# First sets, adapter ranks and the change of halves put in another order

**Profiler page.** The page is one execution under the profiler, slowest core; times in us unless marked ns, Lnnn a source line. Parts: engine busy times, 40 slices in busy tenths (PEclk is TensorE's granted clock), DMA queues, the critical chain, the costliest instruction groups (busy, mean ns, idle before and its releaser), DMA issues.

```text
span 2437.7 us, 41433 instructions
## 1 busy us (share of the span) xinstructions
PE 2383.9 (98%) x16350; PEld 2000.0 (82%) x16350; DVE 1422.3 (58%) x2047; ACT 1125.5 (46%) x1925; POOL 724.3 (30%) x785
## 2 busy tenths in 40 slices
PE   7999999999999999899999999999999899999998
PEld 6887888888888887788878888888887788888887
DVE  4555555656555558655555555565655555555557
ACT  4545555555445454545454555454554322222223
POOL 5323232323333223222232333232234421111111
PEclk9999999999999999999999999999999999999999
DMA  3211111111211122211111111111114222211122
GB/s 131 87 38 55 51 50 47 46 55 38 64 57 46 47 71 90 81 46 54 39 55 46 54 48 47 55 38 55 55 49 147 63 70 61 57 55 56 52 70 78
DMA packets 98216, 146.39 MB, mean 60 GB/s; under 512 B 6768, under 2 KB 76272, under 8 KB 97136
## 3 DMA queue, kind: packets, MB, share of 16 engines
q1 hardware_dynamic: 90096, 119.93, 15.0%
q0 software_dynamic: 7936, 23.86, 3.3%
HBM read 135.38 MB, written 8.39 MB: 59 GB/s over the span
## 4 chain that ended last, share of the span: by engine, by line
PE 52%; DVE 5%; ACT 2%; issue 2%; DMA 0%; DVEq 0%; ACTq 0%; POOLq 0%
PE bank L379 16%; PE bank L381 15%; PE bank L380 15%; PE bank L743 2%; DVE s_lo L1352 1%; PE bank L857 1%; PE bank L729 1%; PE bank L975 1%; PE bank L973 1%; DVE t L1401 0%; ACT snap L1029 0%; DVE tg L1379 0%; DVE vt L1379 0%; PE bank L830 0%; PE bank L955 0%
## 5 line engine op out<-in xcount | busy, mean ns | idle before, releaser
L379 PE MATMUL bank<-t_hi,s_hi 128*128 128x512 f32 x1330 | 540.9, 407 | 19.7 <-DVE tg L1379 6.8
L381 PE MATMUL bank<-t_hi,s_lo 128*128 128x512 f32 x1330 | 521.8, 392 | 0.0
L380 PE MATMUL bank<-t_lo,s_hi 128*128 128x512 f32 x1330 | 521.1, 392 | 0.0
L1029 ACT ACTIVATE snap<-bank 128x512 f32<-128x512 f32 x381 | 227.3, 597 | 309.6 <-PE bank L381 309.5
L1352 DVE TENSOR_TENSOR s_lo<-raw,s_hi 128x512 fp32r<-128x512 f32 x381 | 325.7, 866 | 73.7 <-ACT s_hi L1011 72.8
L525 POOL TENSOR_TENSOR sq_acc<-sq_acc,sq 128x512 f32<-128x512 f32 x124 | 166.3, 1342 | 545.0 <-ACT sq L1049 545.0
L1419 DVE TENSOR_TENSOR acc<-acc,bank 128x512 f32<-128x512 f32 x240 | 164.7, 686 | 280.3 <-PE bank L381 280.2
L379 PEld LDWEIGHTS bank<-t_hi,s_hi 128*128 128x128 f32 x1330 | 250.8, 189 | 90.7 <-issue 21.1
L509 POOL TENSOR_TENSOR raw<-raw 128x256 f32<-128x256 f32 x127 | 98.2, 773 | 683.4 <-DMA raw<-set_w_dram 683.4
L381 PEld LDWEIGHTS bank<-t_hi,s_lo 128*128 128x128 f32 x1330 | 250.3, 188 | 54.3
L380 PEld LDWEIGHTS bank<-t_lo,s_hi 128*128 128x128 f32 x1330 | 250.9, 189 | 45.6 <-issue 0.2
(11 more groups left out here) (152 smaller groups left out, 4370.9 us busy)
## 6 DMA issues: line engine op xcount, KB each, us to landing
raw<-set_w_dram SPq DMA_DIRECT2D x127, 512.0 KB, 3.9
raw_o<-out_w_dram SPq DMA_DIRECT2D x32, 512.0 KB, 4.4
fraw<-ffn_w_dram SPq DMA_DIRECT2D x33, 256.0 KB, 2.7
mb<-misc_dram SPq DMA_DIRECT2D x32, 129.0 KB, 4.2
acc<-x_tok_dram SPq DMA_DIRECT2D x4, 1024.0 KB, 6.0
xst<-x_t_dram SPq DMA_DIRECT2D x4, 1024.0 KB, 11.7
out_dram<-res SPq DMA_DIRECT2D x16, 256.0 KB, 2.0
h_spill_dram<-hst SPq DMA_DIRECT2D x4, 512.0 KB, 4.0
```

The lines of the kernel that those rows point to most:

```text
L379: pe.matmul(dst, w_h, x_h, start=first, stop=False, skip_group_check=open_bank)
L380: pe.matmul(dst, w_h, x_l, start=False, stop=False, skip_group_check=open_bank)
L381: return pe.matmul(dst, w_l, x_h, start=False, stop=last, skip_group_check=open_bank)
L1029: act.activation(snap[:, i, :], bank_of(n, "bcb"[i])[:, :], ACT.Copy).then_inc(snapped, 1)
```

**Starting point.**

- median of three runs: 2438.41 us
- the profiled execution: 2439.5 us, its span 2437.7 us
- TensorE matmul busy: 2383.9 us (98%), 16350 instructions
- VectorE, ScalarE, GpSimd busy: 1422.3, 1125.5, 724.3 us (58%, 46%, 30%)
- mean granted TensorE clock: 0.996
- first sets: 0 to 110 us
- change of halves: about 935 to 1010 us
- adapter ranks: about 1860 to 1940 us

**Computes.**

```python
h = einsum('bct,bcd->bdt', x, cond_w[condition])       # 64 sequences x 32 x 512
qkv = silu(h @ qkv_w.T)                                # 32 heads of 128: q, k, v
scores = einsum('bhnd,bhmd->bhnm', q, k) * diag_decay  # one block of 32: causal, no state carried
o = einsum('bhnm,bhmd->bhnd', scores, v)
o = norm_w * o * rsqrt(mean(o * o) + eps)
x = x + (sigmoid(h @ gate_w.T) * o) @ out_w.T
gate = x @ W_gate.T + 0.5 * (x @ A_gate[l].T) @ B_gate[l].T    # up likewise; l = adapter of the sequence
act = silu(gate) * up
down = act @ W_down.T + 0.5 * (act @ A_down[l].T) @ B_down[l].T
x = x + down @ (alpha * sign(W)).T + bias
```

**Patch.** The loads of sets 1 and 2 wait for the last gather of the first half's mixing matrices rather than the fifth. Weight groups 1 and 2 of set 2 are split inside `first_set`. The last four output projections of the first half leave `tail(0)` for set 65. At set 64 the sums and residues of the new inputs are interleaved with only the four adds that are left, and the joins come ahead of some weight residues; root, scaling and the sum with x are put at other sets. Gathers 5 and 6 get rows of their own (`ag_more`) and are issued earlier, and transpose 4 moves into `tail(1)`. The output weights of even pairs are split at the end of the set on VectorE and later in it on ScalarE; in sets G01 the second join comes ahead of the gate product.

```diff
@@ outs_at
+    if n == SETS + V0:
+        return PAIRS // 2 - 1, 1
     return None
@@ ag_at
-            return ag[:, g, :] if g < 4 else ag_late[:, :]
+            if g < 4:
+                return ag[:, g, :]
+            return [ag_late[:, :], ag_more[:, 0, HALF:TOK], ag_more[:, 1, HALF:TOK], ag_late[:, :]][g - 4]
@@ at_banks
-            return banks[0:2] if g < 4 else banks[6:8]
+            return banks[0:2] if g < 4 else banks[4:6] if g == 4 else banks[6:8]
@@ sync
-            sp.wait_ge(ld_gath[TPC], 16)
+            sp.wait_ge(ld_gath[2 * TPC - 1], 16)
             load_raw(1)
             load_raw(2)
...
+                if w == SETS + 4:
                     sp.wait_ge(out_done, KH * PAIRS)
                     for c in range(CPH):
                         sp.dma_start(xst[:, c, :], x_t[:, c, :]).then_inc(ld_xt[c], 16)
@@ gpsimd
-                if g >= 5:
-                    pool.wait_ge(at_done, g)
+                if g == NG - 1:
+                    pool.wait_ge(at_done, 5)
...
             gather_a(4)
             pool.wait_ge(sq_added, UNITS)
             pool.wait_ge(go_done, UNITS)
+            gather_a(5)
+            gather_a(6)
...
             next_lora(0, 2)
-            gather_a(5)
-            gather_a(6)
+            gather_a(7)
             split_x1(2)
-            gather_a(7)
             split_x1(3)
@@ tensor, tail
-                for k in range(KH):
-                    project_out(pair, 1, k)
+                if half == 1:
+                    for k in range(KH):
+                        project_out(pair, 1, k)
...
                     rank(3)
+                    pe.wait_ge(ms_done, NC)
+                    transpose_a(4)
@@ tensor, after the second unit
             pe.wait_ge(f_acc, KH)
-            transpose_a(4)
             for g in range(4, NG):
@@ scalar, gate_hi
-                    act.wait_ge(x1_done, 2 * CPH)
+                    act.wait_ge(x1_done, 2)
@@ scalar, first_set
                 left_hi(2, 0)
                 right_hi(0, P6)
+                left_hi(2, 1)
                 right_hi(0, P2)
                 form_first(0)
                 right_hi(0, P7)
+                left_hi(2, 2)
@@ scalar, one_set
                 mixed_out(n, 1)
...
-                if n % 8 == Q0 and n > Q0:
-                    out_hi(n // 8 * 2)
...
                 prepare(n, "d")
-                if n == SETS + V1:
+                if n % 8 == Q0 and n > Q0:
+                    out_hi(n // 8 * 2)
+                if n == SETS + Q0:
                     root(0)
@@ scalar, after both halves
             root(1)
+            copy_at(4)
             funit(0, 0)
             funit(0, 1)
-            copy_at(4)
@@ vector, first_set
                 right_lo(0, P6)
+                left_lo(2, 1)
                 right_lo(0, P2)
                 right_sum(0, 2)
                 right_lo(0, P7)
+                left_lo(2, 2)
@@ vector, one_set
                 if n == SETS:
                     pair = PAIRS // 2 - 1
                     add_out(pair, 0, 0)
+                    right_sum(1, 1)
                     add_out(pair, 0, 1)
-                    right_sum(1, 1)
                     add_out(pair, 0, 2)
                     right_lo(1, P6)
+                    right_sum(1, 2)
                     add_out(pair, 0, 3)
                     right_lo(1, P2)
-                    add_out(pair, 1, 0)
-                    right_sum(1, 2)
-                    add_out(pair, 1, 1)
+                    right_sum(1, 3)
                     right_lo(1, P7)
-                    add_out(pair, 1, 2)
                     right_lo(1, P3)
-                    right_sum(1, 3)
-                    add_out(pair, 1, 3)
+                    prepare(n, "a")
+                    prepare(n, "b")
                     right_lo(1, P4)
+                    join(n, 0)
+                    join(n, 1)
+                    prepare(n, "c")
+                    prepare(n, "e")
+                    join(n, 2)
+                    return
...
-                if n == SETS + Q0:
+                if n == SETS + V0:
+                    mean(0, bank_s)
+                if n == SETS + Q1:
                     scale_o(1, 0)
-                    scale_o(1, 1)
...
-                if n % 8 == Q0 and n > Q0:
-                    out_lo(n // 8 * 2)
...
+                if n % 8 == G01:
+                    join(n, 1)
                 if h is not None:
                     gate_value(2 * h)
-                join(n, 1)
+                if n % 8 != G01:
+                    join(n, 1)
...
+                if n % 8 == Q0 and n > Q0:
+                    out_lo(n // 8 * 2)
                 if n == SETS + V0:
                     mean(1, bank_o)
-                if n == SETS + V1:
+                if n == SETS + Q0:
                     scale_o(0, 0)
                     scale_o(0, 1)
                     add_x(0, 0)
                     add_x(0, 1)
@@ vector, tail
                 add_out(pair - 1, 1, 0)
+                if half == 0:
+                    right_lo(1, P5)
```

More of the change, by code:

```diff
@@ L249, in build @@
         rk_lo = sb("rk_lo", [P, 2, TOK], F32R)
+        more_scope = ExitStack()
+        ag_more = sb("ag_more", [P, 2, TOK], F32, more_scope)
+        more_scope.close()
         rk_hi = sb("rk_hi", [P, 2, TOK], F32R)
@@ L334, in build @@
         ones_set = sem("ones_set")
-        ld_ag = [sem(f"ld_ag{n}") for n in range(5)]
+        ld_ag = [sem(f"ld_ag{n}") for n in range(NG)]
         ridx_done, rk_hi_done, rk_lo_done = sem("ridx_done"), sem("rk_hi_done"), sem("rk_lo_done")
@@ L546, in gather_a @@
             def gather_a(g):
-                if g >= 5:
-                    pool.wait_ge(at_done, g)
+                if g == NG - 1:
+                    pool.wait_ge(at_done, 5)
                 pool.indirect_dma_start(ag_at(g), None, a_w,
                                         bass.IndirectOffsetOnAxis(ap=aidx[:, g:g + 1], axis=0)
-                                        ).then_inc(ld_ag[min(g, 4)], 16)
+                                        ).then_inc(ld_ag[g], 16)
             def gather_lora(slot, par, c):
@@ L836, in transpose_a @@
                     pe.wait_ge(ld_late, 48)
-                pe.wait_ge(ld_ag[min(g, 4)], 16 * max(g - 3, 1))
+                pe.wait_ge(ld_ag[g], 16)
                 wait(pe, at_copied, 2 * g)
@@ L908, in downs @@
                             pe.wait_ge(fl_done, FP * bf + FP)
+                        if isinstance(u, int) and u == 1 and n == 0:
+                            pe.wait_ge(at_copied, 10)
                         wait(pe, f_acc, g - 3)
@@ L1084, in prepare @@
                 for w, g, at in LEFT[n % 8]:
-                    if at[0] == slot and n + w < NSETS:
+                    if at[0] == slot and 2 < n + w < NSETS:
                         left_hi(n + w, g)
@@ L1155, in one_set @@
                     right_hi(1, P4)
-                    prepare(n, "a")
-                    prepare(n, "b")
                 mixed_out(n, 2)
@@ L1167, in one_set @@
                     gate_hi(2 * h)
-                if n == SETS - 1:
-                    right_hi(1, P5)
                 form(n, 1)
@@ L1173, in one_set @@
                 form(n, 3)
+                if n == SETS - 1:
+                    right_hi(1, P5)
                 if n == Q0:
@@ L1222, in ranks_hi @@
                 act.wait_ge(rank_masked, GPC * (c + 1))
+                if c == 2:
+                    act.wait_ge(at_done, 7)
                 act.activation(rk_hi[:, :, ck(c)], rk[:, :, ck(c)], ACT.Copy).then_inc(rk_hi_done, 1)
@@ L1406, in gate_lo @@
                 dve.wait_ge(goh_done, u + 1)
+                if h // 2 == PAIRS // 2:
+                    dve.wait_ge(x1_done, 2 * CPH)
                 dve.tensor_tensor(go_lo[:, h % 2, c, :], t1[:, :], go_hi[:, h % 2, c, :].bitcast(F32),
@@ L1448, in prepare @@
                 for w, g, at in LEFT[n % 8]:
-                    if at[1] == slot and n + w < NSETS:
+                    if at[1] == slot and 2 < n + w < NSETS:
                         left_lo(n + w, g)
@@ L1512, in one_set @@
                 prepare(n, "a")
-                if n == SETS + Q0:
+                if n == SETS + V0:
+                    mean(0, bank_s)
+                if n == SETS + Q1:
                     scale_o(1, 0)
-                    scale_o(1, 1)
-                if n == SETS - 1:
-                    right_lo(1, P1)
-                    right_sum(1, 0)
                 added(n, P5)
                 prepare(n, "b")
-                if n % 8 == Q0 and n > Q0:
-                    out_lo(n // 8 * 2)
+                if n == SETS + Q1:
+                    scale_o(1, 1)
                 if n % 8 == V0 and n % SETS > 8:
@@ L1537, in one_set @@
                 added(n, P7)
+                if n == SETS - 1:
+                    right_lo(1, P1)
+                if n == SETS + Q1:
+                    add_x(1, 0)
+                    add_x(1, 1)
                 if h is not None:
@@ L1541, in one_set @@
```

(5 more changed lines are left out.)

**Outcome.** New time over old: 0.9958, so close to no change.

The changed kernel takes 2429.33 us, the median of six runs (2428.86 to 2431.79); the kernel before took 2439.52 us beside it. The ratio is 0.9958 (95% interval 0.9948 to 0.9969): faster by about 10 us, half of what was forecast, and just outside the range. The execution that was profiled is the longest of the six, 2431.79 us.

What follows compares the result with a forecast made beforehand. TensorE, busy 98% of the span, was taken as the bound, so reordering returns only idle and low-clock time. Gains of 5 + 9 + 6 = 20 us gave 2418 us, range 2409 to 2429.

Steps and rivals of the forecast that it cites:

- the first sets: Start of the kernel: residues placed before five conversions remove most of TensorE's 4.55 us wait and half-speed matmuls; 5 us gained.
- the adapter ranks: Early adapter rows: waits of 4.84 and 1.25 us for gathered rows and some 2 us of low clock nearly all go; 9 us.
- the change of halves: Two to three sets behind the switch to the second half: spreading normalisation returns most waiting; net 6 us gained.
- the groups of eight sets: Output weights split later and one join moved before a gate product, once in eight sets: little idle to win, counted nothing.
- strongest way to be slower: Uncovered conversions drop the clock when halves change; later output weights add 1 us waits in 14 groups of eight sets: 2445 us.
- The bringing forward of the mixing: Early in the kernel: weights loaded behind the gathers bring mixing forward 1 to 2 us, perhaps handed back as later weight sums.
- The two waits that the forecast meant to return: TensorE waits of 1.84 and 4.57 us, two to three sets after halves change; spreading normalisation should return most.
- the 3 us feared: New waiting before moved projections are made up: 5.5 us of TensorE cover leaves the tail, VectorE's chain loses 2.7 us.

**Why the forecast had the direction and twice the gain.**

The forecast was 20 us from three stages: 5 at the first sets, 9 at the adapter ranks, 6 at the change of halves, and nothing from the groups of eight sets. The kernel gained 10 us, and the cause that carries most of it is in the term set to nothing.

**What made the kernel faster.** Splitting the output weights of even pairs later is the largest part. ScalarE's 1.35 us on them no longer stand ahead of the copy of a product bank that TensorE's next product needs. With that one order put back, the changed kernel took 2438.84 us against 2440.2 of the kernel before beside it (0.9995), and each group of eight sets took 113.9 us instead of 113.28: 0.62 us in each of 15 sets, 9.3 us. The forecast took the groups as having little idle to win, on the premise that reordering can only return idle time and time at the lower clock. The named waits there are indeed short, as two lines of the kernel before show (a join, and that copy):

```profile
146.75 0.50 PE L379 MATMUL bank<-t_hi,s_hi 128*128 128x512 f32 x1 [0.33 <-DVE tg L1379]
...
186.94 0.47 PE L379 MATMUL bank<-t_hi,s_hi 128*128 128x512 f32 x1 [0.24 <-ACT snap L1029]
```

But a named wait is less than what the engine loses there. Product by product, with the weights split early TensorE falls behind the changed kernel by 0.49 us where its idle column says 0.23, and by another 0.14 us two products on, at one that waits for the join behind that copy and where the column says nothing. The forecast's strongest way to be slower had even priced the later split at a wait of 1 us more in each group; it took 0.62 us off.

**The join ahead of the gate product costs.** It was counted as nothing. It removes a wait of 0.33 us per group, and lengthens that for the next set's weight residue from 0.14 to 1.02 us. With the join alone put back, the groups fell from 113.28 to 113.01 us and the kernel to 2424.15 us. The fall of the groups explains 14 times 0.27, 3.8 us of some 5; the rest is within what the executions vary by (at the mixing of set 2, four profiles of the same code lie 1.75 to 3.21 us behind the kernel before).

**First sets: +3 instead of -5 us.** The step that failed was reading the wait of 4.55 us as the weight residue's alone. That residue was merely the last of two. In the kernel before, ScalarE's copy of P1's bank, which the same product needs, ended at 40.95 us, one microsecond before the wait did at 41.97:

```profile
40.34 0.61 ACT L1029 ACTIVATE snap<-bank 128x512 f32<-128x512 f32 x1
...
40.66 2.61 DVE L1352 TENSOR_TENSOR s_lo<-raw,s_hi 128x512 fp32r<-128x512 f32 x2
```

ScalarE ran in its program's order, and this copy stands behind the conversion of P4's input, which waits for VectorE's chain of sums, and behind three activations. The splits put into that chain and the weights loaded later delayed it, and TensorE waited 7.21 us, until 44.95 us (until 43.85 to 43.93 us in three other variants with the same first sets). With the earlier load alone put back the wait still ended at 43.84 us, on the copy; with the splits alone put back at 43.79 us, on the residue again, the copy by then ending at 42.96. So either of the two alone was enough for about 2 us. With just the two copies moved ahead on ScalarE, P6 started at 40.04 us, the clock stayed at full, and the kernel took 2424.35 us.

The bringing forward of the mixing, 1 to 2 us, did not happen: the last gathers landed earlier, but ScalarE's share of the mixing weights stands behind its copies of the first chunk, and the last mixing products began at 19.12 us instead of 18.80.

**Adapter ranks: -3.4 instead of -9 us.** The two waits for gathered rows did go, as forecast. What was missed is what the gathers' waits had held back: behind those gathers in GpSimd's order stands a split of 4.5 us over 128x2048. GpSimd in the kernel before:

```profile
1919.63 0.94 POOL L550 DMA_INDIRECT ag_late<-a_w_dram,aidx  x1 [5.86 <-PE bank L841]
1920.60 4.53 POOL L573 TENSOR_TENSOR hx_lo<-acc,hx_hi 128x2048 fp32r<-128x2048 f32 x1
```

There the split ran at 1920.60 us, when VectorE had next to nothing to do (1.38 us of work from 1920 to 1930 us). With the gathers freed, it ran at 1896.97 us, across a residue that VectorE makes for unit 1. That residue took 4.62 us instead of 0.69, TensorE waited 2.69 and 0.78 us and ran at 0.66 of the clock over 10 us, and units 0 and 1 gave back 6 us. With the split held until VectorE was past the second unit, the stage gained 9.1 us on the kernel before, the 9 that were forecast, and the kernel took 2424.32 us.

The Trainium skill, page "SBUF — State Buffer", section "Who interferes with whom", says that a VectorE instruction with two SBUF inputs contends with a GpSimd instruction that reads SBUF. Its section "SBUF: two separate sides" says that of such a pair the one that starts first has the shared ports for the whole instruction. The trace agrees: the 0.69 us residue was recorded as 4.62 us, and ended 0.55 us behind GpSimd's end.

**Change of halves: -5 instead of -6 us.** The total of this term held, its parts less so. In five variants that leave it as changed, the stretch from 916 to 1048 us takes 126.15 to 126.23 us against 131.34 before. The two waits that the forecast meant to return came to 6.4 us; 2.7 us stand in their place, 2.02 for the masking of scores and 0.72 for a join, and the clock is still low over 10 us (0.83, before 0.77). Against that, the moved projections left less uncovered than the 3 us feared: one new wait of 0.61 us for a converted input. That these errors nearly cancel is luck.

So the sum is +3, -5 (groups: -9 and +4), -5 and -3, -10 us in all; the forecast's total missed by two stages that gave back all or much of what they had freed, and its direction owes to luck as much as to its reasons: without the gain it had not counted, almost nothing would be left (2438.84 us with the early split of the output weights alone put back).

**What to carry to other kernels.**

A wait is named after whatever ended it last; before removing that, look at what else the same instruction needs and when each was ready, since the second may be one microsecond behind, and in a queue that is worked off in order a short copy is as late as everything ahead of it. Before freeing an engine from a wait, list what stands behind that wait in its queue and what it will then run beside: here a VectorE operation of 0.69 us with two inputs in SBUF took 4.62 us beside a GpSimd operation of 4.54 us that reads SBUF too. In a loop whose TensorE is 98% busy, a helper's operation placed between a product and the copy that frees its bank can cost more than the idle column shows (here 0.62 us, where it showed 0.23), and it is paid in every round.

**What the runs showed that was not expected.**

Time lost to the other engine is booked as busy time: VectorE's residue of 0.69 us stood in the trace as 4.62 us of work, with no idle before it beyond a wait for ScalarE of 1.09 us. The same goes for the string of short operations at the first sets, where both sides grow: GpSimd's sums of 0.72 us became up to 1.71 us and VectorE's conversions of 1.22 us became 1.75 us. Loading the weights earlier moved the collision, and TensorE's wait behind it ended no earlier.

TensorE's clock fell behind some waits and not others of like length: 0.90 and then 0.93 in the changed kernel behind waits of 0.76 and 1.09 us, 0.83 in the variant with the output weights split early, and 1.00 in the kernel before and in the five other variants behind the same two. That cost 1.5 and 1.4 us of the two executions; what decides it stays open.
